# Loading the layers' weights after the head's, and reordering TensorE and VectorE in tiles 2 to 5 of a recommender head

## The chip, the cores and the metric

One NeuronCore of a Trainium2 chip. The metric is the device time of one execution in microseconds. Engines are written as in the profile: PE is TensorE (PEld its weight loads), DVE is VectorE, ACT is ScalarE, POOL is GpSimd, SP is SyncE, which here issues the plain DMAs.

## What is computed

For 2048 pairs (user, item):

```python
all_embed = concatenate([users_emb_w[users], items_emb_w[items]], axis=1)   # 32 + 32 columns
h = relu(all_embed @ w1.T + b1)                                             # 128
h = relu(h @ w2.T + b2)                                                     # 128
head_in = concatenate([one_hot(items, 1250), h], axis=1)                    # 1250 + 128
return sigmoid(head_in @ w_head.T + b_head)                                 # 2048 x 1250, float32
```

The one-hot part of the product is a row lookup: row `item` of the transposed head. The kernel gathers that row together with the item's embedding.

## The kernel before, in words

The 2048 pairs are 16 tiles of 128, one pair a partition. For each tile POOL issues two indirect DMAs: `item_gather(t)` (L174) brings 32 + 1250 float32 for each item (656 KB a tile), `user_gather(t)` (L181) brings 32 float32 for each user (16 KB a tile). Both count on `s_rows[t]`. The order on POOL is item t+1, then user t; from tile 4 on, `item_gather(t)` first waits until tile t-4 has landed. No gather waits for any arithmetic.

For each tile DVE rounds the 64 embedding columns to float32r (`split_emb`, L229) and writes the rest beside them (L231). PE transposes the pair (`transpose`, L346) into `ps_x`, DVE copies that to `embT` (`copy_embT`, L235), PE runs layer 1 (L351, L352), ACT the relu (L304), PE layer 2 (L361), ACT two relus (`h2T_hi`, L308, and `h2T_f`, L313), DVE the difference `h2T_lo` (`split_h2`, L239). The head for one tile is four passes over 1250 columns in three matmuls each (`one_pass`, L365): the bias pass, hi x hi, hi x lo and the lo pass (`lo_pass`, lo x hi), all summed in `acc[t % 2]` in PSUM. DVE adds the gathered rows in two halves (`add_part(t, 0)` and `add_part(t, 1)`, L252), ACT takes the sigmoid of each half (L318) and SP stores it (L160, 320 KB a half).

The order on each engine is written out by hand. PE's round for tile t is: bias pass of t (after `s_sum` says that tile t-2 was added), layer 1 of t+1, hi x hi and hi x lo of t, layer 2 of t+1, transpose of t+2, lo pass of t. For tiles 2 to 13 this is a loop over pairs of tiles. DVE's round is: add half 0 of t-1, `split_h2(t)`, `split_emb(t+2)`, add half 1 of t-1, `copy_embT(t+2)`.

At the start, SP asks for the pairs (L152), the 640 KB of hidden head weights `w_hid_f` (L153), layer 1's weights `w1T_f` twice, 32 KB each (L155), and layer 2's `w2T_sb`, 64 KB (L156). ACT rounds the head's weights in three chunks (L299) and copies the float32 values into `acc[1]` (L300), and DVE takes their difference (`split_hidden`, L221). DVE splits `w1T_f` in two passes (L212, L214). PE runs warm-up matmuls (L416) in the gaps. Tiles 0 and 1 have an order of their own (L255 to L270 on DVE, L426 to L454 on PE): `bank_hi(0, 0)` (L395, L399) stands right ahead of `transpose(1)`, and `bias_pass(1)` waits until all three chunks of `split_hidden` are done.

Of the kernel before, what the change touches and what calls it, by code (L numbers as in the profile page):

```python
# [6 lines left out]
BANK = 512  # L7
SLOTS = 2
IN_FLIGHT = 4
WARM = 3  # L10
WARM_SHORT = (4, 3)
HALVED = tuple(range(1, 14))
# [3 lines left out]
ALU = mybir.AluOpType  # L16
ACT = mybir.ActivationFunctionType
F32 = mybir.dt.float32
# [4 lines left out]
def rec_head_kernel(nc, pairs, user_rows, item_rows, w1T, b1, w2T, b2, w_hiddenT, b_head, out):  # L23
# [9 lines left out]
    TILES = B // P  # L33
    LAST = TILES - 1
# [10 lines left out]
    def parts_until(t):  # L45

        return sum(len(p) for p in parts[:t + 1])
# [3 lines left out]
        return sum(BANKS for u in range(t + 1) if u not in HALVED)  # L51

    assert B % P == 0 and H1 == P and H2 == P and 2 * K1 == P and item_rows.shape[1] == ITEM_ROW
    assert TILES > IN_FLIGHT and LAST % 2 == 1

    assert all(parts_until(t) == 2 * t + 3 for t in range(LAST - 1))

# [4 lines left out]
    with ExitStack() as ctx:  # L62
# [12 lines left out]
        w1T_f = sb("w1T_f", [2 * K1, H1], F32)  # L75
        w1T_hi = sb("w1T_hi", [2 * K1, H1], F32R)
        w1T_lo = sb("w1T_lo", [2 * K1, H1], F32R)
        w2T_sb = sb("w2T_sb", [H1, H2], F32)
        b12_rows = sb("b12_rows", [2, P], F32)
        b12_sb = sb("b12_sb", [P, 2], F32)  # L80
# [6 lines left out]
        bias_parts = sb("bias_parts", [P, N], F32R)  # L87
        bias_sel = sb("bias_sel", [P, P], F32R)
# [12 lines left out]
        ps_h = psum("ps_h", [P, BANK], F32)  # L101

        s_idx = sem("s_idx")
        s_w1 = sem("s_w1")
        s_w2 = sem("s_w2")
        s_b12 = sem("s_b12")
        s_b12_T = sem("s_b12_T")
# [42 lines left out]
        @block.sync  # L150
        def _(sp):
            sp.dma_start(idx[:], pairs_v).then_inc(s_idx, 16)  # L152
            sp.dma_start(w_hid_f[:], w_hiddenT).then_inc(s_hidden, 16)  # L153
            for half in range(2):
                sp.dma_start(w1T_f[half * K1:(half + 1) * K1, :], w1T).then_inc(s_w1, 16)  # L155
            sp.dma_start(w2T_sb[:], w2T).then_inc(s_w2, 16)  # L156
            for t in range(TILES):
                for i, (c, n) in enumerate(stores[t][:-1] if t == LAST else stores[t]):
                    sp.wait_ge(s_prob, parts_until(t) if t in STORED_WHOLE else parts_until(t - 1) + i + 1)
                    sp.dma_start(out_v[:, t * N + c:t * N + c + n], logits(t, c, n)).then_inc(s_out, 16)  # L160
            sp.wait_ge(s_out, 16 * sum(len(s) for s in stores))
# [31 lines left out]
        @block.vector  # L193
        def _(dve):
            nc.vector.memset(ident[:], 0.0).then_inc(s_zero, 1)
            nc.vector.memset(warm_pe[:], 0.0).then_inc(s_warm_pe, 1)  # L196
            nc.vector.memset(warm[:], 0.0).then_inc(s_const, 1)
            nc.vector.memset(bias_sel[:].bitcast(F32), 0.0).then_inc(s_const, 1)
            nc.vector.memset(bias_parts[:].bitcast(F32), 0.0).then_inc(s_const, 1)
            dve.wait_ge(s_const, 3)  # L200
            nc.vector.memset(bias_sel[0:1, :].bitcast(F32), 1.0).then_inc(s_const, 1)
            nc.vector.memset(bias_sel[LO_ROW:LO_ROW + 1, :].bitcast(F32), 1.0).then_inc(s_const, 1)
            dve.wait_ge(s_bhead, 32)
            nc.vector.tensor_copy(bias_hi[LO_ROW:LO_ROW + 1, :], bias_f[LO_ROW:LO_ROW + 1, :]).then_inc(s_bias_hi, 1)
            dve.wait_ge(s_bias_hi, 1)
            nc.vector.tensor_tensor(bias_parts[LO_ROW:LO_ROW + 1, :], bias_f[LO_ROW:LO_ROW + 1, :],
                                    bias_hi[LO_ROW:LO_ROW + 1, :].bitcast(F32),
                                    ALU.subtract).then_inc(s_bias_lo_row, 1)
            dve.wait_ge(s_b12_T, 1)
            nc.vector.tensor_copy(b12_sb[:], ps_h[:, 0:2]).then_inc(s_b12_sb, 1)  # L210
            dve.wait_ge(s_w1, 32)
            nc.vector.tensor_copy(w1T_hi[:], w1T_f[:]).then_inc(s_w1_parts, 1)  # L212
            dve.wait_ge(s_w1_parts, 1)
            nc.vector.tensor_tensor(w1T_lo[:], w1T_f[:], w1T_hi[:].bitcast(F32), ALU.subtract).then_inc(s_w1_parts, 1)  # L214

            def split_hidden(i):

                c, n = chunks[i]
                dve.wait_ge(s_hid_hi, i + 1)
                dve.wait_ge(s_hid_f, i + 1)  # L220
                nc.vector.tensor_tensor(w_hid_lo[:, c:c + n], acc[1][:, c:c + n], w_hid_hi[:, c:c + n].bitcast(F32),  # L221
                                        ALU.subtract).then_inc(s_hid_lo, 1)

            def split_emb(t):
                dve.wait_ge(s_rows[t], 32)
                if t >= 1:

                    dve.wait_ge(s_xT, t)
                nc.vector.tensor_copy(emb[:, 0:K1].bitcast(F32R), embedding(t)).then_inc(s_emb_hi, 1)  # L229
                dve.wait_ge(s_emb_hi, t + 1)  # L230
                nc.vector.tensor_tensor(emb[:, K1:2 * K1], embedding(t), emb[:, 0:K1], ALU.subtract).then_inc(s_emb, 1)  # L231

            def copy_embT(t):
                dve.wait_ge(s_xT, t + 1)
                nc.vector.tensor_copy(embT[:], ps_x[:, 0:P]).then_inc(s_embT, 1)  # L235

            def split_h2(t):
                dve.wait_ge(s_h2, t + 1)
                nc.vector.tensor_tensor(h2T_lo[t % SLOTS][:], h2T_f[:], h2T_hi[t % SLOTS][:].bitcast(F32),  # L239
                                        ALU.subtract).then_inc(s_h2_lo, 1)  # L240

            def add_rows(t):
                for i in range(len(parts[t])):
                    add_part(t, i)

            def add_part(t, i):
                c, n = parts[t][i]
                if t in HALVED:
                    dve.wait_ge(s_acc, t)
                else:  # L250
                    dve.wait_ge(s_bank_acc, banks_until(t - 1) + i + 1)
                nc.vector.tensor_tensor(logits(t, c, n), acc[t % SLOTS][:, c:c + n], logits(t, c, n),  # L252
                                        ALU.add).then_inc(s_sum, 1)

            split_hidden(0)  # L255
            split_emb(0)
            copy_embT(0)
            split_hidden(1)
            split_hidden(2)
            split_emb(1)  # L260
            split_h2(0)
            copy_embT(1)
            add_part(0, 0)
            split_emb(2)
            add_part(0, 1)
            copy_embT(2)
            split_h2(1)
            add_part(0, 2)
            split_emb(3)
            copy_embT(3)  # L270
            for t in range(2, LAST - 1):
                add_part(t - 1, 0)
                split_h2(t)
                split_emb(t + 2)
                add_part(t - 1, 1)
                copy_embT(t + 2)
            add_part(LAST - 2, 0)
            split_h2(LAST - 1)
            add_part(LAST - 2, 1)
            split_h2(LAST)  # L280
            add_rows(LAST - 1)
            add_rows(LAST)
# [60 lines left out]
        def _(pe):  # L343
            def transpose(t):
                pe.wait_ge(s_emb, t + 1)
                nc.tensor.transpose(ps_x[:, 0:P], emb[:], ident[:]).then_inc(s_xT, 1)  # L346
# [7 lines left out]
            def next_layer_1(t):  # L354

                pe.wait_ge(s_h2, t)
                layer_1(t)

            def layer_2(t, sums=second_layer(1)):
                pe.wait_ge(s_h1, t + 1)  # L360
                nc.tensor.matmul(sums, w2T_sb[:], h1T[:], start=True, stop=True).then_inc(s_l2, 1)  # L361

            def one_pass(s, h, w, first, end, banks=chunks):
                for c, n in banks:
                    last = nc.tensor.matmul(acc[s][:, c:c + n], h, w[:, c:c + n], start=first, stop=end)  # L365
                return last
# [7 lines left out]
            def hi_pass(t, s):  # L374
                pe.wait_ge(s_h2_hi, t + 1)
                one_pass(s, h2T_hi[s][:], w_hid_hi, False, False)

            def hi_lo_pass(s):
                one_pass(s, h2T_hi[s][:], w_hid_lo, False, False)

            def lo_pass(t, s):
                pe.wait_ge(s_h2_lo, t + 1)
                one_pass(s, h2T_lo[s][:], w_hid_hi, False, True).then_inc(s_acc, 1)
# [69 lines left out]
            transpose(3)  # L453
            lo_pass(1, 1)  # L454

            with pe.Fori(1, LAST // 2) as i:
                for s in range(SLOTS):
                    t = 2 * i + s

                    pe.wait_ge(s_sum, 4 * i + (2 * s - 1))  # L460
                    one_pass(s, bias_sel[:], bias_parts, True, False)
                    next_layer_1(t + 1)
                    hi_pass(t, s)
                    hi_lo_pass(s)
                    layer_2(t + 1)
                    transpose(t + 2)
                    lo_pass(t, s)
# [41 lines left out]
```

## Time and profile before

| | us |
|---|---|
| median of 3 runs | 66.25 (66.15 to 67.66) |
| the profiled execution's own time | 67.07 |
| its span (first to last instruction) | 65.3 |
| PE busy | 56.5 (87%) |
| DVE busy | 45.4 (70%) |
| ACT busy | 42.0 (64%) |
| POOL busy | 31.4 (48%) |
| DMA | 21.84 MB, mean 335 GB/s |

The trace's clock starts at the first instruction, and its times run to 65.3; 1.8 us of the execution lie outside of it. A row of the timeline reads: start, duration, engine (SPq is a DMA issue on SP), line, operation, output <- input, shapes, count, and in brackets the idle time of that engine just before with what ended it. The granted TensorE clock was 1.00 in every slice (that is 2.4 GHz; the lower level, 1.2 GHz, would stand as 0.50).

### The profile page before, as it was taken

The page shows a single profiled execution, that of the slowest core. Times are in us where ns is not written, and L with a number is a line of the kernel's source. Part 1 is how long each engine was busy: PE and PEld are TensorE (multiplying, and loading weights), DVE is VectorE, ACT ScalarE, POOL GpSimd, SP SyncE. Part 2 cuts the span into 40 slices and gives each one's busy share as a digit, 9 for nine tenths or more (in the row PEclk, how much of TensorE's full clock was granted, in tenths as well). Part 3 has the DMA queues.
Part 4 walks back from the last instruction along what each step waited for, and adds up shares of the span by engine and source line. Part 5 has one row for each costly group of instructions (what it writes and reads, how often), then busy time and mean ns, then how long its engine had stood idle before and what let it go on. Part 6 is the DMA issues. An engine that isn't in the chain of part 4 may idle for free.

```text
span 65.3 us, 991 instructions
## 1 busy us (share of the span) xinstructions
PE 56.5 (87%) x299; PEld 44.7 (69%) x299; DVE 45.4 (70%) x114; ACT 42.0 (64%) x92; POOL 31.4 (48%) x37
## 2 busy tenths in 40 slices
PE   0999999849999998998799999999999999999000
PEld 0442688437788877886688888888888888788000
DVE  4886466057939859692988988879888887988400
ACT  0696902305866767677577687878768787979600
POOL 2388768868867877780768655787000000000000
PEclk9999999999999999999999999999999999999999
DMA  0698988999999999999999999999999999888980
GB/s 0 93 363 232 273 297 324 312 288 345 242 364 342 381 335 301 344 410 409 407 403 386 399 413 412 423 402 421 402 411 399 417 386 403 325 314 335 369 296 8
DMA packets 8027, 21.84 MB, mean 335 GB/s; under 512 B 1236, under 2 KB 2134, under 8 KB 8024
## 3 DMA queue, kind: packets, MB, share of 16 engines
q0 software_dynamic: 2816, 10.77, 46.7%
q1 hardware_dynamic: 5056, 10.91, 44.5%
q10 hardware_dynamic: 152, 0.13, 0.7%
q8 instruction: 1, 0.02, 0.1%
q14 instruction: 2, 0.02, 0.1%
HBM read 11.56 MB, written 10.24 MB: 334 GB/s over the span
## 4 chain that ended last, share of the span: by engine, by line
PE 44%; POOL 24%; DMA 14%; issue 8%; DVE 2%; ACT 1%
PE acc L365 30%; POOL rows L174 14%; DMA rows<-user_rows,idx 11%; POOL rows L181 11%; PE ps_h L361 3%; DMA idx<-pairs 3%; PE ps_x L346 2%; PE acc L395 2%; PE acc L389 2%; PE acc L405 2%; PE acc L399 2%; PE ps_h L352 2%; ACT rows L318 1%; DVE rows L252 1%; PE ps_h L351 1%
## 5 line engine op out<-in xcount | busy, mean ns | idle before, releaser
L252 DVE TENSOR_TENSOR rows<-acc,rows 128x625 f32<-128x625 f32 (+2 forms) x35 | 25.9, 748 | 3.3 <-PE acc L365 2.7
L318 ACT ACTIVATE rows<-rows 128x625 f32<-128x625 f32 (+2 forms) x35 | 23.5, 677 | 1.8 <-DVE rows L252 1.6
L174 POOL DMA_INDIRECT rows<-item_rows,idx x16 | 15.4, 963 | 8.2 <-DMA rows<-user_rows,idx 4.3
L181 POOL DMA_INDIRECT rows<-user_rows,idx x16 | 15.5, 971 | 4.9 <-issue 4.9
L304 ACT ACTIVATE h1T<-ps_h,b_sb 128x128 f32<-128x128 f32 x16 | 5.9, 367 | 8.9 <-PE ps_h L352 8.9
L365 PE MATMUL acc<-bias_parts,bias_sel 128*128 128x512 f32 (+1 forms) x42 | 10.7, 362 | 0.0
L365 PE MATMUL acc<-w_hid_hi,h2T_lo 128*128 128x512 f32 (+1 forms) x39 | 10.7, 381 | 0.0
L365 PE MATMUL acc<-w_hid_hi,h2T_hi 128*128 128x512 f32 (+1 forms) x39 | 10.2, 370 | 0.0
L416 PE MATMUL acc<-warm_pe 128*128 128x128 f32 (+1 forms) x26 | 8.3, 471 | 1.6 <-DVE warm_pe L196 1.6
L365 PE MATMUL acc<-w_hid_lo,h2T_hi 128*128 128x512 f32 (+1 forms) x39 | 9.6, 355 | 0.0
L308 ACT ACTIVATE h2T_hi<-ps_h,b_sb 128x128 fp32r<-128x128 f32 x15 | 5.5, 366 | 5.6 <-PE ps_h L361 5.5
L365 PEld LDWEIGHTS acc<-bias_parts,bias_sel 128*128 128x128 f32 x42 | 6.8, 189 | 1.4
L229 DVE CAST emb<-rows 128x64 fp32r<-128x64 f32 x16 | 3.3, 207 | 6.2 <-DMA rows<-user_rows,idx 6.0
L365 PEld LDWEIGHTS acc<-w_hid_lo,h2T_hi 128*128 128x128 f32 x39 | 6.3, 189 | 1.0
L416 PEld LDWEIGHTS acc<-warm_pe 128*128 128x128 f32 x26 | 4.4, 232 | 3.7 <-issue 2.1
L365 PEld LDWEIGHTS acc<-w_hid_hi,h2T_lo 128*128 128x128 f32 x39 | 6.5, 193 | 0.6
L365 PEld LDWEIGHTS acc<-w_hid_hi,h2T_hi 128*128 128x128 f32 x39 | 6.4, 190 | 0.8 <-ACT h2T_hi L308 0.2
L346 PE MATMUL ps_x<-ident,emb 128*128 128x128 f32 x16 | 4.6, 289 | 2.4 <-DVE emb L231 2.2
L235 DVE CAST embT<-ps_x 128x128 fp32r<-128x128 f32 x16 | 4.6, 286 | 2.4 <-PE ps_x L346 2.3
L361 PE MATMUL ps_h<-h1T,w2T_sb 128*128 128x128 f32 x30 | 6.2, 287 | 0.0
L313 ACT ACTIVATE h2T_f<-ps_h,b_sb 128x128 f32<-128x128 f32 x15 | 5.4, 360 | 0.0
L361 PEld LDWEIGHTS ps_h<-h1T,w2T_sb 128*128 128x128 f32 x30 | 4.5, 189 | 1.2 <-ACT h1T L304 0.4
(44 smaller groups left out, 58.6 us busy)
## 6 DMA issues: line engine op xcount, KB each, us to landing
probs<-rows SPq DMA_DIRECT2D x20, 312.5 KB, 7.4
probs<-rows SPq DMA_DIRECT2D x3, 625.0 KB, 5.6
probs<-rows SPq DMA_DIRECT2D x6, 256.0 KB, 2.9
w_hid_f<-w_hiddenT SPq DMA_DIRECT2D x1, 625.0 KB, 4.4
rows<-item_rows,idx POOLq DMA_INDIRECT x16, 7.0
rows<-user_rows,idx POOLq DMA_INDIRECT x16, 6.4
probs<-rows SPq DMA_DIRECT2D x2, 113.0 KB, 4.2
probs<-rows ACTq DMA_DIRECT2D x1, 113.0 KB, 3.1
```

What stands on the lines that cost most here:

```text
L174: nc.gpsimd.indirect_dma_start(out=rows[:, at + UD:at + ROW], out_offset=None, in_=item_rows, in_offset=bass.IndirectOffsetOnAxis(ap=idx[: ...
L181: nc.gpsimd.indirect_dma_start(out=rows[:, at:at + UD], out_offset=None, in_=user_rows, in_offset=bass.IndirectOffsetOnAxis(ap=idx[:, 2 * ...
L235: nc.vector.tensor_copy(embT[:], ps_x[:, 0:P]).then_inc(s_embT, 1)
L252: nc.vector.tensor_tensor(logits(t, c, n), acc[t % SLOTS][:, c:c + n], logits(t, c, n), ALU.add).then_inc(s_sum, 1)
L304: nc.scalar.activation(h1T[:], ps_h[:, 0:P], ACT.Relu, bias=b12_sb[:, 0:1]).then_inc(s_h1, 1)
L308: nc.scalar.activation(h2T_hi[t % SLOTS][:], second_layer(t), ACT.Relu, bias=b12_sb[:, 1:2]).then_inc(s_h2_hi, 1)
L313: nc.scalar.activation(h2T_f[:], second_layer(t), ACT.Relu, bias=b12_sb[:, 1:2]).then_inc(s_h2, 1)
L318: nc.scalar.activation(logits(t, c, n), logits(t, c, n), ACT.Sigmoid).then_inc(s_prob, 1)
L346: nc.tensor.transpose(ps_x[:, 0:P], emb[:], ident[:]).then_inc(s_xT, 1)
L361: nc.tensor.matmul(sums, w2T_sb[:], h1T[:], start=True, stop=True).then_inc(s_l2, 1)
L365: last = nc.tensor.matmul(acc[s][:, c:c + n], h, w[:, c:c + n], start=first, stop=end)
L416: nc.tensor.matmul(acc[0][:, 0:cols], warm_pe[:, 0:P], warm_pe[:, 0:cols], start=True, stop=True)
```

## The change

SP waits for `s_hidden` (the landing of `w_hid_f`) before it issues the loads of `w1T_f` and `w2T_sb`. On DVE `split_hidden(0)` moves ahead of the copy of the two layer biases, and the split of `w1T_f` moves behind `split_emb(0)`, still ahead of `copy_embT(0)`. For tiles 2 to 5 (`EARLY = 6`), PE runs the lo pass of t ahead of the transpose of t+2, and DVE runs the second half's add of t-1 ahead of `split_emb(t+2)`. These four rounds are written out on PE, and the loop starts at tile 6 with its old order.

```diff
--- before.py
+++ after.py
@@ -7,6 +7,7 @@
 BANK = 512
 SLOTS = 2
 IN_FLIGHT = 4
+EARLY = 6
 WARM = 3
 WARM_SHORT = (4, 3)
 HALVED = tuple(range(1, 14))
@@ -51,7 +52,7 @@
         return sum(BANKS for u in range(t + 1) if u not in HALVED)
 
     assert B % P == 0 and H1 == P and H2 == P and 2 * K1 == P and item_rows.shape[1] == ITEM_ROW
-    assert TILES > IN_FLIGHT and LAST % 2 == 1
+    assert TILES > IN_FLIGHT and LAST % 2 == 1 and EARLY % SLOTS == 0
 
     assert all(parts_until(t) == 2 * t + 3 for t in range(LAST - 1))
 
@@ -151,6 +152,8 @@
         def _(sp):
             sp.dma_start(idx[:], pairs_v).then_inc(s_idx, 16)
             sp.dma_start(w_hid_f[:], w_hiddenT).then_inc(s_hidden, 16)
+
+            sp.wait_ge(s_hidden, 16)
             for half in range(2):
                 sp.dma_start(w1T_f[half * K1:(half + 1) * K1, :], w1T).then_inc(s_w1, 16)
             sp.dma_start(w2T_sb[:], w2T).then_inc(s_w2, 16)
@@ -206,13 +209,6 @@
             nc.vector.tensor_tensor(bias_parts[LO_ROW:LO_ROW + 1, :], bias_f[LO_ROW:LO_ROW + 1, :],
                                     bias_hi[LO_ROW:LO_ROW + 1, :].bitcast(F32),
                                     ALU.subtract).then_inc(s_bias_lo_row, 1)
-            dve.wait_ge(s_b12_T, 1)
-            nc.vector.tensor_copy(b12_sb[:], ps_h[:, 0:2]).then_inc(s_b12_sb, 1)
-            dve.wait_ge(s_w1, 32)
-            nc.vector.tensor_copy(w1T_hi[:], w1T_f[:]).then_inc(s_w1_parts, 1)
-            dve.wait_ge(s_w1_parts, 1)
-            nc.vector.tensor_tensor(w1T_lo[:], w1T_f[:], w1T_hi[:].bitcast(F32), ALU.subtract).then_inc(s_w1_parts, 1)
-
             def split_hidden(i):
 
                 c, n = chunks[i]
@@ -220,6 +216,10 @@
                 dve.wait_ge(s_hid_f, i + 1)
                 nc.vector.tensor_tensor(w_hid_lo[:, c:c + n], acc[1][:, c:c + n], w_hid_hi[:, c:c + n].bitcast(F32),
                                         ALU.subtract).then_inc(s_hid_lo, 1)
+
+            split_hidden(0)
+            dve.wait_ge(s_b12_T, 1)
+            nc.vector.tensor_copy(b12_sb[:], ps_h[:, 0:2]).then_inc(s_b12_sb, 1)
 
             def split_emb(t):
                 dve.wait_ge(s_rows[t], 32)
@@ -252,8 +252,11 @@
                 nc.vector.tensor_tensor(logits(t, c, n), acc[t % SLOTS][:, c:c + n], logits(t, c, n),
                                         ALU.add).then_inc(s_sum, 1)
 
-            split_hidden(0)
             split_emb(0)
+            dve.wait_ge(s_w1, 32)
+            nc.vector.tensor_copy(w1T_hi[:], w1T_f[:]).then_inc(s_w1_parts, 1)
+            dve.wait_ge(s_w1_parts, 1)
+            nc.vector.tensor_tensor(w1T_lo[:], w1T_f[:], w1T_hi[:].bitcast(F32), ALU.subtract).then_inc(s_w1_parts, 1)
             copy_embT(0)
             split_hidden(1)
             split_hidden(2)
@@ -268,7 +271,13 @@
             add_part(0, 2)
             split_emb(3)
             copy_embT(3)
-            for t in range(2, LAST - 1):
+            for t in range(2, EARLY):
+                add_part(t - 1, 0)
+                split_h2(t)
+                add_part(t - 1, 1)
+                split_emb(t + 2)
+                copy_embT(t + 2)
+            for t in range(EARLY, LAST - 1):
                 add_part(t - 1, 0)
                 split_h2(t)
                 split_emb(t + 2)
@@ -453,7 +462,17 @@
             transpose(3)
             lo_pass(1, 1)
 
-            with pe.Fori(1, LAST // 2) as i:
+            for t in range(2, EARLY):
+                s = t % SLOTS
+                pe.wait_ge(s_sum, parts_until(t - SLOTS))
+                one_pass(s, bias_sel[:], bias_parts, True, False)
+                next_layer_1(t + 1)
+                hi_pass(t, s)
+                hi_lo_pass(s)
+                layer_2(t + 1)
+                lo_pass(t, s)
+                transpose(t + 2)
+            with pe.Fori(EARLY // 2, LAST // 2) as i:
                 for s in range(SLOTS):
                     t = 2 * i + s
 
```

## Rows read from the trace of the kernel before

**Rows 1.** Page, the chain that ended last, shares of the span by engine.
```profile
PE 44%; POOL 24%; DMA 14%; issue 8%; DVE 2%; ACT 1%
```

**Rows 2.** The same chain in order of time: start us, us, what.
```profile
23.37 7.47 DMA rows<-user_rows,idx
...
34.56 0.11 PE ps_x L346
34.67 1.15 PE acc L365 x6
```

**Rows 3.** Timeline of the weight loads of PE's transposes (tiles 4, 5, 7, 8, 10).
```profile
21.23 0.14 PEld L346 LDWEIGHTS ps_x<-ident,emb 128*128 128x128 f32 x1
...
24.65 0.14 PEld L346 LDWEIGHTS ps_x<-ident,emb 128*128 128x128 f32 x1 [0.49 <-DVE emb L231]
...
31.41 0.14 PEld L346 LDWEIGHTS ps_x<-ident,emb 128*128 128x128 f32 x1 [0.84 <-DVE emb L231]
...
34.29 0.14 PEld L346 LDWEIGHTS ps_x<-ident,emb 128*128 128x128 f32 x1
...
40.00 0.14 PEld L346 LDWEIGHTS ps_x<-ident,emb 128*128 128x128 f32 x1
```

**Rows 4.** Timeline of DVE's first embedding pass (tiles 5, 7, 8, 10).
```profile
23.92 0.42 DVE L229 CAST emb<-rows 128x64 fp32r<-128x64 f32 x1 [0.69 <-DMA rows<-user_rows,idx]
...
30.86 0.20 DVE L229 CAST emb<-rows 128x64 fp32r<-128x64 f32 x1 [1.30 <-DMA rows<-user_rows,idx]
...
33.62 0.20 DVE L229 CAST emb<-rows 128x64 fp32r<-128x64 f32 x1 [0.26 <-DMA rows<-user_rows,idx]
...
39.37 0.20 DVE L229 CAST emb<-rows 128x64 fp32r<-128x64 f32 x1 [0.22 <-DMA rows<-user_rows,idx]
```

**Rows 5.** Timeline of the start: the head's weights landed, then SP's issues.
```profile
5.60 0.63 ACT L299 ACTIVATE w_hid_hi<-w_hid_f 128x512 fp32r<-128x512 f32 x1 [0.58 <-DMA w_hid_f<-w_hiddenT]
...
1.65 1.20 SPq L155 DMA_DIRECT2D w1T_f<-w1T  x2
...
2.89 0.59 SPq L156 DMA_DIRECT2D w2T_sb<-w2T  x1
```

**Rows 6.** DMA issues: KB each, median us from issue to landing.
```profile
w1T_f<-w1T SPq DMA_DIRECT2D x2, 32.0 KB, 3.7
w2T_sb<-w2T SPq DMA_DIRECT2D x1, 64.0 KB, 5.1
```

**Rows 7.** Timeline of tile 0 and of the wait for tile 1.
```profile
7.77 0.29 DVE L214 TENSOR_TENSOR w1T_lo<-w1T_f,w1T_hi 128x128 fp32r<-128x128 f32 x1
...
9.66 0.29 DVE L235 CAST embT<-ps_x 128x128 fp32r<-128x128 f32 x1 [0.42 <-PE ps_x L346]
...
10.10 0.30 PE L351 MATMUL ps_h<-embT,w1T_hi 128*128 128x128 f32 x1
...
11.11 0.46 PE L361 MATMUL ps_x<-h1T,w2T_sb 128*128 128x128 f32 x2
...
12.37 0.39 PE L399 MATMUL acc<-w_hid_lo,h2T_hi 128*128 128x512 f32 x1
...
13.43 0.20 DVE L229 CAST emb<-rows 128x64 fp32r<-128x64 f32 x1 [2.58 <-DMA rows<-user_rows,idx]
...
14.03 0.30 PE L346 MATMUL ps_x<-ident,emb 128*128 128x128 f32 x1 [1.28 <-DVE emb L231]
```

**Rows 8.** The stores' line: us from issue to landing, over 31 stores.
```profile
DMA to landing us min/median/max: 2.5/6.4/9.7
```

**Rows 9.** Timeline, the second half's add of tile 4.
```profile
31.28 0.80 DVE L252 TENSOR_TENSOR rows<-acc,rows 128x625 f32<-128x625 f32 x1
```

**Rows 10.** Windows: busy us of PE, PEld, DVE, ACT, POOL (instructions), granted clock, DMA share, GB/s.
```profile
12.00:14.00 2.00, 0.75 (x4) 0.30 (x2) 0.53 (x3) 0.24 (x1) 1.57 (x2) 1.00 0.93 316
14.00:16.30 2.30, 2.27 (x12) 1.82 (x12) 1.53 (x6) 0.92 (x3) 1.69 (x3) 1.00 0.91 316
...
31.40:34.30 2.90, 2.89 (x17) 2.47 (x18) 2.52 (x7) 1.73 (x4) 2.02 (x3) 1.00 1.02 405
```

## The prediction

> **What bounds the kernel now.** I read the chain of work that ended last, first by engine and then in order of time, and the timeline of the places where it changes hands. The chain is PE's for 44% of the span, POOL's for 24%, a DMA's for 14% [rows 1]. In order of time it runs down POOL's issues of gathers to the user gather of tile 7, issued at 23.37, waits 7.47 us for its landing, and from then on is PE without a gap to the end [rows 2]. So two things bound the kernel: up to 31 us the arrival of gathered rows, after it the length of PE's round. The length stands in the transposes' weight loads: from tile 8 (34.29) to tile 10 (40.00) is two rounds, 2.855 us each [rows 3]. From tile 4 (21.23) to tile 8 (34.29) are four rounds in 13.06 us, where four undisturbed ones would take 11.42: 1.64 us are lost there [rows 3]. The losses are visible as PE waiting for the embedding pass, 0.49 us for tile 5 and 0.84 for tile 7 [rows 3], and that pass waited for a DMA, 0.69 and 1.30 us [rows 4].
>
> The reader should see one more thing in rows 4: tiles 8 and 10, which cost PE nothing, also waited for their rows, 0.26 and 0.22 us. Behind the last stall, PE is only just behind the landings. From the pass that a landing releases to the transpose it takes 0.55 us (30.86 to 31.41) [rows 3, 4]. Tile 8 landed by 33.62, so its transpose could have begun at 34.17 and did at 34.29: room of 0.12. Tile 10 landed by 39.37, could have begun at 39.92 and did at 40.00: room of 0.08 [rows 3, 4]. And the gathers wait for earlier landings, never for arithmetic, so an earlier PE doesn't make the rows come sooner.
>
> **The weights asked for later.** The head's weights had landed at 5.60, and from then SP would issue. The two loads of w1T take 1.20 us to issue and w2T follows 1.24 us behind the first (1.65 to 2.89) [rows 5]: w1T's second at about 6.2, w2T at about 6.85. Landing took 3.7 us for w1T and 5.1 for w2T [rows 6], partly behind the head's weights, in future beside the gathers. I take the same times: w1T at 9.9, w2T at 11.95. The bounds are 2.5 and 9.7, the quickest and slowest store [rows 8]: w1T between 8.7 and 15.9, w2T between 9.35 and 16.55.
>
> What covers it is the wait for tile 1. Its rows let DVE go at 13.43 after 2.58 us idle, and PE's transpose at 14.03 after 1.28 us idle [rows 7]. Behind w1T's landing stand two split passes of at most 0.29 each and the copy, 0.29, and 0.15 to layer 1 (9.95 to 10.10); from layer 1 (10.10) to the end of the last matmul ahead of transpose 1 (12.37 + 0.39) it was 2.66 [rows 7]. So w1T may land by 14.03 - 2.66 - 0.15 - 0.87 = 10.35 for nothing. Layer 2 began at 11.11 [rows 7] and may slip by the same 1.28: w2T may land by 12.39. By my values both fit, with about 0.4 us to spare. Queued behind the waiting DVE instruction are the copy of the transposed tile and two splits of head weights, and bias pass 1 on PE waits for those; they lie within the same 2.58 us of DVE's idle time. Beyond these points each microsecond delays tiles 1 to 4, and that isn't the end's loss either before the stalls of tiles 5 to 7 are used up, 1.64 us, and the 0.58 of the next part. SP itself has nothing queued but stores, whose first waits for tile 0's sigmoid. The gain is nothing: what ends the wait there is tile 1's rows, and the change removes no byte ahead of them. The other moves on DVE at the start lie in idle time too.
>
> **The lo pass ahead of the transpose.** It adds nothing; it is worth what PE would have stood idle, up to a lo pass. Six matmuls, a lo and a bias pass, take 1.15 us on the chain [rows 2], one pass 0.575. For tile 7 the transpose starts at 31.41 as before, for its rows are no earlier, but the lo pass of tile 5 is done by then: the following work comes 0.575 earlier. The cost: between transpose and layer 1 only a bias pass is left. The transpose takes 0.30, and from the copy's start to layer 1 it is 0.44 [rows 7], 0.74 with nothing for the semaphores, against 0.11 + 0.575 = 0.685 that PE's stream takes for the transpose and the bias pass [rows 2]. That is 0.06 us a round where no rows are late, at most twice ahead of tile 7, and PE waits for tile 7's rows anyway. I cost it at zero; if that cover were gone it would be 0.06 x 4 = 0.24. PE's code grows by the four rounds that are written out. The trace shows no price for that: at the loop's own turn between tiles 8 and 10 nothing was lost [rows 3]. I take nothing; a fetch of code as long as the quickest landing, 2.5 us [rows 8], would be the upper bound, and ahead of tile 7 it would still lie within what C, below, counts as cover, but for 0.3.
>
> **Both adds ahead of the split.** Where rows are late, the second add no longer stands behind them: tile 4's (31.28) can start earlier by the 1.30 us that DVE idled ahead of it [rows 4, 9], and tile 2's by 0.69 for the same reason. In return the copy waits for a transpose that comes a lo pass later, and the next first add stands behind it: some 0.3 us later, the transpose's length [rows 7]. No wait of PE follows, since a bias pass needs the tile two back. What does follow is that 320 KB of stores come up to 1.3 us earlier, into a stretch where the DMA engines are full (share 1.02, 405 GB/s [rows 10]), while tiles 7 and 8 are under way. If every such byte went ahead of the gathers, they would land 320/405 = 0.79 us later; if none did, or if the earlier store left the engines freer behind it, not at all or even sooner. I take nothing: by the time tile 10 lands, which leaves PE the least room, both kernels have asked for the same stores.
>
> **The sum.** From tile 7 on PE is 0.575 ahead. Tile 8's rows leave 0.12 of it, tile 10's 0.08; contention, the weights, the code and the round without late rows are costed at nothing. That is a gain of 0.1 us, with 0.6 gained and 0.7 lost (0.79 less 0.1) as the ends. Against the profiled execution's 67.07 it gives 66.97. The runs' median is 0.82 below that execution, and the same 0.1 off it gives 66.15.
>
> **The rivals.**
> A, the gain stays: landings of tiles 8 and 10 are scattered from run to run, and where they aren't the bound the 0.575 holds, 65.65; if PE's whole loss of 1.64 went, 64.6. For it: only two tiles leave so little room. Against: nothing makes rows come sooner. Chance 0.22, of which 0.04 beyond 2%.
> B, contention: each store byte that comes earlier takes the place of a gather's byte, and tiles 7 and 8 land 0.4 to 0.79 later; less the 0.1 of room that is 66.55 to 66.95. For it: the share of 1.02 [rows 10], and that a 16 KB gather took 7.47 us [rows 2], which can't be its own transfer at 405 GB/s: it waits its turn. Against it: the backlog of tile 7's rows was built up before 27 us, where the stores move least. Chance 0.18. The Trainium skill, "DMA: Bandwidth & Descriptors", section "Queues, rings and completion order", has each DMA engine serve the queues that have work in turn, packet by packet; by that rule a store that is there earlier takes turns from the gathers at once, and the gain of 0.1 would turn into this loss. The long landing agrees with it.
> C, slower by a wait in place of another: w1T or w2T lands late. It decides from 10.35 and 12.39 plus 2.2 us (1.64 + 0.58), so from a landing of 12.6 and 14.6. At the upper bounds, 15.9 and 16.55, it costs 3.3 and 2.0: 69.5 or 68.2. For it: DMA share 0.93 in that stretch [rows 10]. Against: w2T landed in 5.1 us issued at 2.89, with gathers already under way [rows 5, 6]. Chance 0.06, of which 0.04 over 2%.
> D, PE's clock: PE stands idle for w1T ahead of layer 1, and the granted clock falls to 1.2 GHz. Then the matmuls of 14.0 to 16.3, 2.27 us busy [rows 10], double, and those of a second such stretch: 4.5 less the 2.2 of cover, 68.5. Against: with 0.75 us busy in 2.00 the clock stayed at 1.00 [rows 10]. The Trainium skill, "TensorE: Matmul & The Clock Gate", section "Part 1: The HAM clock gate", says that an idle array is set to half its clock; by that rule a long wait for w1T would do it. Chance 0.02.
> E, that the change does nothing of what it says can't be told from the forecast by time: the weights stay hidden and the landings stay where they are. Both have 0.52 together.
>
> **The numbers.** Forecast 66.15, chance 0.52, spread 65.9 to 66.5. Two per cent of 66.25 is 1.3 us, about what a measurement of this kernel can tell from no change; it lies at 64.9 and 67.6. Faster by over that: 0.04 of A. Slower: 0.04 of C, 0.02 of D and 0.01 for B's end: 0.07. Within: 0.89. The range takes in the forecast, A down to 65.4 and B to its end: 65.4 to 67.0, with some 0.1 left out below and 0.08 above.
>
> **What would show it.** Right: w1T's split ends by 10.4; tile 1's embedding pass still waits for its rows near 13.4; PE's wait for tile 5 gone; tile 7's transpose still released by rows near 31, with layer 1 following 0.8 us behind its start; and a new PE wait for tile 8 or 10. Wrong: landings of tiles 7 and 8 moved by over 0.3 us either way, PE waiting for h1T or w1T's parts before 14 us with the transpose of tile 1 later than 14.1, or layer 1 waiting for the copy in each of the four rounds. The forecast fails above all if the landings of rows aren't fixed by the DMA engines' load as I assume.

## The result and the profile after

In this comparison the changed kernel was slower. The ratio of its time to that of the kernel before is 1.0136, with a 95% interval of 1.0079 to 1.0193; the medians of ten executions each are 67.57 us (66.84 to 68.37) after and 67.12 us (66.15 to 68.49) before. (The ratios in this document take only the executions within 1.5% of the quickest of their kernel, for the last comparison 4 of 13; medians, means and counts take all.) The forecast was 66.15, within 65.4 to 67.0. The difference is small against the scatter of one kernel's executions, which is over 2 us; later comparisons of the same kernel gave +0.69 and +0.14 us in the median, the last of them with a ratio under 1.

The two profiled executions alone would have told the opposite: 66.89 us after (span 65.1) against 67.07 before. So their difference is read first, and then comes the question how typical they are. The weight loads of PE's transposes for tiles 3 to 8 of the kernel after, in the timeline:

```profile
18.65 0.14 PEld L355 LDWEIGHTS ps_x<-ident,emb 128*128 128x128 f32 x1
22.09 0.14 PEld L355 LDWEIGHTS ps_x<-ident,emb 128*128 128x128 f32 x1
25.09 0.14 PEld L355 LDWEIGHTS ps_x<-ident,emb 128*128 128x128 f32 x1
28.07 0.14 PEld L355 LDWEIGHTS ps_x<-ident,emb 128*128 128x128 f32 x1
31.06 0.14 PEld L355 LDWEIGHTS ps_x<-ident,emb 128*128 128x128 f32 x1
34.17 0.14 PEld L355 LDWEIGHTS ps_x<-ident,emb 128*128 128x128 f32 x1 [0.69 <-DVE emb L231]
```

The waits for tiles 5 and 7 are gone, but the rounds from tile 4 to 7 last 3.00, 2.98 and 2.99 us, not 2.855. Tile 8's transpose is now the one that waits, and stands at 34.17 against 34.29 [rows 3]: 0.12 us earlier, just the room that tile 8's rows left. Its embedding pass in DVE's timeline says the same:

```profile
33.63 0.20 DVE L229 CAST emb<-rows 128x64 fp32r<-128x64 f32 x1 [0.95 <-DMA rows<-user_rows,idx]
```

So does the chain that ended last, in order of time:

```profile
25.91 7.70 DMA rows<-user_rows,idx
...
34.17 0.33 PE ps_x L355
```

The embedding pass of tile 8 starts where it did, 33.62 in rows 4. The chain hands over one tile later than in rows 2.

The start of the kernel after, in the timeline:

```profile
5.14 1.16 SPq L158 DMA_DIRECT2D w1T_f<-w1T  x2
...
11.11 0.49 PE L370 MATMUL ps_x<-h1T,w2T_sb 128*128 128x128 f32 x2 [0.53 <-DMA w2T_sb<-w2T]
...
13.72 0.20 DVE L229 CAST emb<-rows 128x64 fp32r<-128x64 f32 x1 [3.43 <-DMA rows<-user_rows,idx]
...
14.33 0.31 PE L355 MATMUL ps_x<-ident,emb 128*128 128x128 f32 x1 [1.54 <-DVE emb L231]
```

The head's weights are there at 5.14 instead of 5.60 [rows 5], and tile 0's work moves ahead with them; then PE waits 0.53 us for w2T and 1.54 us for tile 1, where it had waited 1.28 [rows 7]. The earlier start is worth nothing, and PE has more idle time ahead of tile 1. Tile 1's rows came later too: its embedding pass began at 13.72 instead of 13.43 [rows 7]. The prediction had said that the change removes no byte ahead of them; but the 128 KB of w1T and w2T now move closer to them, and whether that is the cause is not shown. In six of the seven traces with deferred weights that pass began between 13.71 and 13.84 (13.29 in the seventh), in the eleven others between 13.00 and 14.32, half of them by 13.43.

Four theories came out of this. R: the longer rounds cost 4 x 0.145 = 0.58 us, and ordinary executions have fewer late rows to set against it. W: the deferred weights, or tile 1's rows behind them, come too late. C: PE's added idle time lets TensorE's granted clock fall in more executions. A: the earlier adds and their stores cost through later landings.

### The profile page after: what moved, and what is told of

Read it like the earlier page. It is cut to its first block, busy times and chain, and to the rows that moved or that the text cites. A ratio compares the mean times of both kernels' runs of the same rounds, so it can differ in the third digit from the quotient of the medians.

```text
span 65.1 us, 977 instructions
## 1 busy us (share of the span) xinstructions
PE 56.0 (86%) x299; PEld 44.4 (68%) x299; DVE 45.0 (69%) x114; ACT 41.7 (64%) x92; POOL 31.3 (48%) x37
## 4 chain that ended last, share of the span: by engine, by line
PE 40%; POOL 27%; DMA 15%; issue 9%; DVE 2%; ACT 1%
PE acc L374 26%; POOL rows L177 15%; POOL rows L184 12%; DMA rows<-user_rows,idx 12%; PE ps_h L370 3%; DMA idx<-pairs 3%; PE ps_x L355 2%; PE acc L404 2%; PE acc L398 2%; PE acc L414 2%; PE acc L408 2%; ACT rows L327 1%; PE ps_h L361 1%; DVE rows L252 1%; PE ps_h L360 1%
```

## Experiments

**One part at a time.** First the start alone (SP's wait and DVE's new order there).

> Only the start of the change: the layers' weights asked for after the head's landed, with DVE's new order at the start; tiles 2 to 13 as before. Theory R (the round's length): w1T and w2T are hidden by the wait for tile 1, so ratio to before 1.000 to 1.004. Rival W (the weights): the slowdown of 1.36% is here; the deferred loads share the DMA engines with the gathers of tiles 0 and 1, tile 1's rows land 0.3 us later and PE waits for w2T, so ratio 1.008 to 1.014.

Measured: 1.0018 (0.9952 to 1.0084), as R expects; only the upper end touches what W expects. Tile 1's later rows cost no time that shows. Then the tiles' part alone.

> Only the other part: lo pass ahead of the transpose and both adds ahead of the split in tiles 2 to 5; the loads and DVE's start as before. Theory R: four rounds last 2.99 us in place of 2.855, 0.55 us, so ratio 1.006 to 1.010, and the transposes of tiles 4 to 7 stand 2.95 to 3.0 us apart. Rival W: 0.998 to 1.002.

Measured: 1.0092 (1.0028 to 1.0157), as R expects, though the medians are only 0.1 us apart, 67.14 against 67.04 us. The round in the timeline of this kernel:

```profile
21.97 0.27 PE L353 MATMUL ps_x<-ident,emb 128*128 128x128 f32 x1
...
22.00 0.81 PE L372 MATMUL acc<-bias_parts,bias_sel 128*128 128x512 f32 x3
...
22.28 0.29 DVE L236 CAST embT<-ps_x 128x128 fp32r<-128x128 f32 x1 [0.60 <-PE ps_x L353]
...
22.69 0.19 PEld L358 LDWEIGHTS ps_h<-embT,w1T_hi 128*128 128x128 f32 x1 [0.18 <-issue]
22.72 0.30 PE L358 MATMUL ps_h<-embT,w1T_hi 128*128 128x128 f32 x1
```

DVE had been idle 0.60 us and took the transposed tile the moment that it was there; the weight load of layer 1 on PE still stood idle 0.18 us until 22.69. From the transpose's start to layer 1's weight load it is 0.72 us, to layer 1's matmul 0.75. The bias pass begins 0.03 us behind the transpose's start, at 22.00, and with its 0.575 layer 1's matmul could have begun at 22.575: it began 0.145 later. The transposes stand 3.0 us apart (21.86, 24.87, 27.87, 30.87).

Then PE's half alone, with DVE's order as before (the diff is shortened to what changes in a round):

```diff
                 layer_2(t + 1)
-                transpose(t + 2)
                 lo_pass(t, s)
+                transpose(t + 2)        # tiles 2 to 5, DVE unchanged
```

> Only PE's half of that part: lo pass ahead of the transpose in tiles 2 to 5, DVE in its old order (split of tile t+2 ahead of the second add), loads as before. Theory R: layer 1 waits for the copy of the transposed tile, which has only a bias pass to hide behind; DVE's order does not matter, so the same as the whole tiles' part, 1.006 to 1.010. Rival A (the adds): the second add and its store coming earlier are what costs, through landings; then this run is 1.000 and the rounds stay at 2.855.

Measured: 1.001 (0.995 to 1.007). The interval reaches only theory R's lower end, and 1.000 was what A expected. A had also expected rounds of 2.855 us, and they are as long as R says (below). The means of all executions, 66.82 us here and 66.97 for the whole tiles' part, don't tell the two kernels apart, so the time leaves room for A beside R. The trace also shows what the moved adds are good for. With DVE's old order a late tile holds up the second add, and PE's bias pass waits for that:

```profile
24.48 0.20 DVE L230 CAST emb<-rows 128x64 fp32r<-128x64 f32 x1 [1.09 <-DMA rows<-user_rows,idx]
...
25.75 0.53 PEld L366 LDWEIGHTS acc<-bias_parts,bias_sel 128*128 128x128 f32 x3 [0.58 <-DVE rows L253]
```

Its undisturbed round (28.51 to 31.50) took 2.99 us, so DVE's order has no part in the length of the round.

**The kernel before again.**

> The kernel before, unchanged, for a second trace of it. Both theories: ratio 1.000 within its interval. If theory R holds, this trace shows how much the stalls for late rows vary from one execution to another (1.64 us in the one on which the prediction rests); a stall well under that means that the change had little to win in an ordinary execution. If it is again 1.6 us or over, the prediction's gain must have been given back elsewhere.

Measured: 0.9951 (0.987 to 1.0032), its profiled execution 66.24 us:

```profile
18.45 0.14 PEld L346 LDWEIGHTS ps_x<-ident,emb 128*128 128x128 f32 x1
21.72 0.14 PEld L346 LDWEIGHTS ps_x<-ident,emb 128*128 128x128 f32 x1 [0.34 <-DVE emb L231]
...
33.40 0.14 PEld L346 LDWEIGHTS ps_x<-ident,emb 128*128 128x128 f32 x1
```

Five rounds in 14.95 us, where 5 x 2.855 is 14.27: 0.68 us lost to late rows, against 1.64 in the trace on which the prediction rests. How late rows are changes by a microsecond from one execution to the next. Where they cost 0.68 us there is about as much to win as the rounds cost.

**The price without late rows.** To take the lateness away, of each part of tiles 0 to 9 only 128 columns are stored:

```diff
+                    n = 128 if t < 10 else n
                     sp.dma_start(out_v[:, t * N + c:t * N + c + n], logits(t, c, n)).then_inc(s_out, 16)
```

> The kernel before, but of each part of tiles 0 to 9 only 128 columns are stored, so that the DMA engines have room and rows should come in time. It prices the lateness of rows: 0.4 to 1.6 us faster than before if late rows are the loss ahead of 34 us (ratio 0.976 to 0.994), and the transposes of tiles 3 to 9 stand 2.855 us apart without a wait. If they are still late, the gathers' own bytes set their landing, not the stores.

> The tiles' part of the change with the same shortened stores. With no late rows nothing can be gained by the lo pass ahead of the transpose, so its price stands bare. Theory R: slower than light_before by 4 rounds x 0.14 us = 0.55 us, 0.8% of the time, the transposes 3.0 us apart up to tile 7. Rival A (the adds and their earlier stores cost through landings): with light stores no difference, under 0.2 us.

Measured: 0.9852 (0.9767 to 0.9938) and 0.9847 (0.9793 to 0.9901), the medians 67.14 and 66.13 us. That looks like a verdict against R, but these two don't compare well: 4 of 6 executions of the first and 2 of 6 of the second had a mean granted clock under 0.968. In the first one's trace tile 1's rows were late (its embedding pass began at 14.32), PE was busy 0.38 us between 12 and 14, and the granted clock was 0.52 and 0.63 between 16 and 20 us. The transposes of tiles 3 to 8 already show the price: 14.26 us without the tiles' part (20.36 to 34.62), 14.78 with it (18.23 to 33.01). The pair was run again with a filler, 4 unneeded 128-column matmuls into an unused part of `ps_x` ahead of the transpose of tile 1 (the comment says what `filler` issues):

```diff
+            filler(4)      # 4 x matmul(ps_x[:, 2 * P:3 * P], warm_pe[:, 0:P], warm_pe[:, 0:P])
             transpose(1)
```

> The kernel before with of each part of tiles 0 to 9 only 128 columns stored, and with 4 unneeded matmuls ahead of the transpose of tile 1: neither late rows nor a fall of the clock are left. A narrow baseline: transposes of tiles 3 to 8 in 14.27 us, low clocks at most 1 of 12, ratio to before 0.975 to 0.985.

> The tiles' part of the change under the same two conditions. Theory R: its bare price of 0.5 to 0.6 us over light_before_filled, in the median of all executions; transposes of tiles 3 to 8 in 14.8 us. If the two don't differ, the longer rounds are absorbed behind them and don't explain the loss.

Measured: medians of 65.13 us (64.90 to 65.92) and 65.92 us (65.48 to 66.45), six executions each, none with a clock under 0.968: 0.79 us apart; the means, 65.26 and 65.97, 0.71, with a 95% interval of 0.23 to 1.18. The ratios to before are 0.9800 (0.971 to 0.989) and 0.9885 (0.9795 to 0.9975). The weight loads of the transposes of tiles 3 and 8 in the first's timeline:

```profile
18.11 0.14 PEld L347 LDWEIGHTS ps_x<-ident,emb 128*128 128x128 f32 x1
...
32.38 0.14 PEld L347 LDWEIGHTS ps_x<-ident,emb 128*128 128x128 f32 x1
```

The same in the second's:

```profile
19.04 0.14 PEld L354 LDWEIGHTS ps_x<-ident,emb 128*128 128x128 f32 x1 [0.26 <-DVE emb L233]
...
33.77 0.14 PEld L354 LDWEIGHTS ps_x<-ident,emb 128*128 128x128 f32 x1
```

14.27 us against 14.73. With hardly a late row in these rounds, the tiles' part costs about half a microsecond in the trace and 0.7 to 0.8 in the time. The two traces are 1.4 us apart at the end; the other 0.93 us arose ahead of tile 3, before any changed round, where tile 0's rows came late in the second (its transpose at 9.94 instead of 9.07). So 0.5 us is what can be put down to the rounds. That they have this price is shown, and A alone doesn't explain the loss: with light stores it had expected under 0.2. Whether A adds something with full stores is not shown.

**Another place for layer 1.** If layer 1 waits for the copy, 0.21 us more cover should end the wait:

```diff
-                next_layer_1(t + 1)
-                hi_pass(t, s)
+                pe.wait_ge(s_h2, t + 1)
+                one_pass(s, h2T_hi[s][:], w_hid_hi, False, False, chunks[:1])
+                layer_1(t + 1)
+                one_pass(s, h2T_hi[s][:], w_hid_hi, False, False, chunks[1:])
```

> The kernel after, with layer 1 of tile t+1 behind the first 512-column matmul of the hi x hi pass in tiles 2 to 5, so that the copy of the transposed tile has 0.21 us more to hide behind. Theory R: the rounds go back to 2.86 us while the protection against late rows stays; 0.5 us faster than after_again, ratio to before 0.997 to 1.003. If the round stays at 3.0 us, the copy isn't what layer 1 waits for; if the rounds are 2.86 and the time isn't better, the landings of rows take the gain back.

Measured: 1.0048 (0.9999 to 1.0097). The rounds did go back, to 2.86, 2.87 and 2.91 us:

```profile
22.78 0.14 PEld L355 LDWEIGHTS ps_x<-ident,emb 128*128 128x128 f32 x1
25.64 0.14 PEld L355 LDWEIGHTS ps_x<-ident,emb 128*128 128x128 f32 x1
28.51 0.14 PEld L355 LDWEIGHTS ps_x<-ident,emb 128*128 128x128 f32 x1
31.42 0.14 PEld L355 LDWEIGHTS ps_x<-ident,emb 128*128 128x128 f32 x1
```

So layer 1 did wait for the copy. The time is above what was expected, and only 0.32 us under the kernel after beside it (67.60 against 67.92). This kernel has the change's start, and 4 of its 12 executions a mean clock under 0.968; that the rest belongs to this is argued, not shown.

**The clock.** The kernel after, beside the last three:

> The kernel after, unchanged, beside the others on one chip. Theory R plus nothing for the weights: 1.006 to 1.010. Rival S (the two parts add up to more, or TensorE's clock falls in more executions because PE has two waits ahead of tile 1): again 1.012 to 1.015, and several executions with a mean granted clock under 0.967.

Measured: a median of 67.92 against 67.23 us; 5 of 6 executions had a mean clock under 0.968; with one execution left over, there is no ratio. In its trace PE's busy time was 0.57 us between 12 and 14 us, and the granted clock was 0.81, 0.50 and 0.84 in the three windows of 2 us from 14 to 20. The start alone, again:

> The start of the change alone, a second time, on the chip of these runs. Theory C: its share of executions with a mean clock under 0.968 is that of the kernel after, 3 to 6 of 12, and its median is 0.2 to 0.5 us over that of the kernel before. Theory R alone: clocks and median as before, ratio 1.000 to 1.004.

Measured: 1.0004 (0.9923 to 1.0086), the median 67.57 against 67.41 us, 4 of 13 under 0.968. The median is 0.16 us over before, short of C's 0.2 to 0.5, the share of low clocks is as C expects. Its profiled execution, 68.88 us, shows what can happen. DVE and PE in its timeline:

```profile
11.31 0.23 DVE L257 CAST w1T_hi<-w1T_f 128x128 fp32r<-128x128 f32 x1 [2.12 <-DMA w1T_f<-w1T]
...
12.21 0.45 PE L354 MATMUL ps_h<-embT,w1T_hi 128*128 128x128 f32 x1 [1.97 <-DVE embT L235]
```

Then windows of 2 us: length, PE's busy time (instructions), granted clock, DMA share and GB/s:

```profile
8.00:10.00 2.00, 0.98 (x10) 1.00 0.85 254
10.00:12.00 2.00, 0.24 (x3) 0.89 0.99 370
12.00:14.00 2.00, 1.79 (x6) 0.50 1.05 384
14.00:16.00 2.00, 2.00 (x8) 0.50 0.95 330
16.00:18.00 2.00, 2.00 (x8) 0.50 0.93 264
18.00:20.00 2.00, 1.76 (x10) 0.90 0.87 229
```

w1T's split could begin only at 11.31. PE was busy 0.24 us in two, and the granted clock then stood at 0.50, that is 1.2 GHz, for 6 us. The weight load of tile 1's transpose came at 15.76 instead of 14.00 and tile 8's at 35.56 instead of 34.29, although from tile 3 to tile 8 PE waited for no row. The Trainium skill, "TensorE: Matmul & The Clock Gate", section "Part 1: The HAM clock gate", says that an idle array is throttled to 1.2 GHz; the trace shows that level, behind two microseconds that were idle but for 0.24 us. Little work did not always lead to it: between 12 and 14 us PE was busy 0.57 us in the trace of after_again, where the clock fell, and 0.57 us in that of after_third, where it stayed at 1.00. Then the idle time was filled, in the kernel after with 2 such matmuls ahead of the wait for w2T and 4 ahead of tile 1's transpose, in the kernel before with the 4:

> The kernel after, with 2 unneeded 128-column matmuls ahead of the wait for w2T and 4 ahead of the transpose of tile 1 (0.26 us each, results read by nobody), in the time in which PE stands idle. Theory C (TensorE's clock): where PE is idle ahead of tile 1 the granted clock falls to 1.2 GHz for about 4 us in some executions (seen in after_again at 15 to 19 us), and the change makes that more frequent, 10 of 19 executions of it had a mean clock under 0.968 against some 7 of 64 of the kernel before. With PE kept busy none falls: at most 1 of 12 under 0.968, and the median is 0.3 to 0.5 us under that of the kernel after, ratio 1.006 to 1.010 (what the longer rounds cost remains). Rival: the clock has no part in it, the median is as after_again's and the share of low clocks too.

> The kernel before, with 4 unneeded 128-column matmuls ahead of the transpose of tile 1. Theory C: few executions of the kernel before have the low clock, so it wins 0 to 0.2 us in the median, ratio 0.996 to 1.001, none of 12 under 0.968. If the matmuls delay tile 1 (rows early), up to 0.3 us slower.

Measured: 0.9977 (0.9921 to 1.0034) and 0.9971 (0.9901 to 1.0041), medians 67.74 and 67.27 against 67.41 us; 1 of 12 under 0.968 in each. The falls are nearly gone, the time isn't better. For the kernel after the trace has a reason: where w1T is late (its split at 10.56, layer 1 at 11.46 after 1.11 us idle), the filler stands on the path, and tile 1's transpose came at 14.98 although its rows had been there since 13.84:

```profile
11.46 0.30 PE L360 MATMUL ps_h<-embT,w1T_hi 128*128 128x128 f32 x1 [1.11 <-DVE embT L235]
...
14.20 1.05 PE L429 MATMUL ps_x<-warm_pe 128*128 128x128 f32 x8
```

Last, the wait itself is taken away and the rest of the change left:

```diff
-            sp.wait_ge(s_hidden, 16)
```

> The kernel after, all but SP's wait: the layers' weights are asked for at once as in the kernel before, DVE's new order at the start and the tiles' part stay. Theory C with W (late w1T and w2T leave PE idle, and the clock falls): low clocks back to the share of the kernel before, 0 to 3 of 12 under 0.968, median 0.3 to 0.5 us under after_third, ratio 1.004 to 1.010. Rival: no difference to after_third, then the wait has no part in it and the whole loss is the tiles'.

> The kernel after once more beside these, since its share of executions with a low clock and its median are what the others are measured against: 3 to 8 of 12 under 0.968, ratio 1.007 to 1.014, median 0.5 to 0.9 us over before.

Measured: 1.0011 (0.9943 to 1.008) without the wait, 0.9937 (0.9863 to 1.0011) for the kernel after; the medians of all executions stand the other way round, 67.05 without the wait and 67.51 with it, beside 67.37 for the kernel before. Without the wait the median is 0.46 under after_third, as expected, but the means are alike, 67.50 and 67.44, and 2 of 12 executions under 0.968 against 4 of 13 tell little; the ratio is under what was expected. This pair doesn't show that the wait costs time. The kernel after missed its own: 0.14 us over before, not 0.5 or more. Executions with a mean granted clock under 0.968, all runs together:

| kernels | executions under 0.968 |
|---|---|
| layers' weights deferred, no filler (after, after again, after third, layer 1 later, start alone twice) | 25 of 69 |
| weights asked for at once, no filler (before, before again, tiles only, lo only, after without the wait, 6 each of the two light ones) | 26 of 164 |
| filler ahead of tile 1 | 2 of 42 |

The index is coarse, since the clock also falls at the end of an execution, where PE has little left to do (0.70 to 1.00 in the last 6 us of the traces). In the 18 traces it sorts rightly: the four executions with a mean of 0.96 or less are those whose clock was under 1.00 between 8 and 26 us (0.81 to 0.91), three of them with deferred weights; in the fourteen others it was 1.00 there, and the mean 0.973 or more. The share is higher with deferred weights in each of the four later comparisons too: 3 of 12, 9 of 18, 4 of 13 and 4 of 13, against 3 of 35, 1 of 17, 6 of 29 and 3 of 23 of the kernel before beside them. What goes with a fall: over all 32 recorded executions of the kernel after, the median was 67.16 us over the index and 67.88 under it. A share that is higher by 0.2 is then worth an estimated 0.1 to 0.2 us in the mean, which is too little for these times to show.

**A version to beat both.** The kernel before's start with the filler, and the tiles' part with layer 1 later:

> A candidate to beat both: start of the kernel before with the 4 unneeded matmuls, the tiles' part of the change (lo pass ahead of the transpose, both adds ahead of the split), and layer 1 behind the first hi x hi matmul in tiles 2 to 5. Rounds of 2.86 us and 0.575 us of protection against late rows: ratio 0.992 to 0.998. If landings of tiles 8 to 10 take it back, 0.998 to 1.002.

Measured: 1.0134 (1.0065 to 1.0202), six executions. It missed; the quickest of the six took 67.19 us. In its trace the rows of tiles 2, 3, 4 and 8 were late (transposes of tiles 2 to 4 at 16.08, 18.86 and 23.09). Why its rows were late was not found out, and theory A is not excluded here. No version was found that is clearly faster than the kernel before.

## Why the prediction was wrong

- **The bounds and the landings: right for the two profiled executions, by luck in part.** Tile 8's pass began where it had (33.63), and the change gained the 0.12 us at tile 8 that was read off rows 3 and 4. But in other traces with the tiles' part PE waited 0.68 us for tile 8 (without SP's wait), 0.17 (tiles' part alone) or not at all (after_third), so this room is no property of the kernel.
- **The round where no rows are late: mis-sized, and costed at nothing.** This is the step that failed. The prediction put 0.06 us a round, 0.74 of chain against 0.685 of cover, and cost it at zero since "PE waits for tile 7's rows anyway". The chain was right in size: 0.75 from the transpose's start to layer 1's matmul (21.97 to 22.72). The cover was too large: "0.11 + 0.575" counts 0.11 us of the transpose itself, which the chain's 0.30 holds already, and from the transpose's start there is 0.03 + 0.575. So the round is 0.145 us longer; the change's four rounds cost 0.5 us in the trace, and the time was 0.7 to 0.8 longer with light stores. Layer 1 waiting for the copy is a sign of being wrong that the prediction had named itself. In the profiled execution the price is hidden, as PE then waits 0.69 us for tile 8 anyway; in executions with fewer late rows it isn't.
- **The cover, 1.64 us of stalls: one execution's.** The second trace of the same kernel lost 0.68, and the rounds from tile 3 to 8 of weights_again lost nothing (21.29 to 35.56). A gain that depends on lateness was set against a price that doesn't. That the landings might not be fixed is what the prediction had itself called its weakest point.
- **The base.** 66.25 was the median of three executions. Over ten it was 67.12, over the later comparisons 67.04 to 67.41. The profiled execution's 67.07, which the prediction corrected down by 0.82, was the ordinary one in time, though not in its stalls. Of the 1.42 us between 66.15 and 67.57, 0.87 come from that, 0.45 from the change and 0.10 from the gain that was forecast.
- **The weights: the values near, the cover too thin.** w2T was forecast for 11.95 and PE took it at 11.11 and at 10.90 in two traces, sooner. w1T was forecast for 9.9 with a limit of 10.35. Its split began by 8.8 in three traces with deferred weights, but at 10.42, 10.44, 10.56 and 11.31 in the four others, each beyond the limit. What a landing beyond the limit does was rival C's and D's matter, and the two can belong together: late w1T, then idle PE, then half the clock, in two of these four traces. They were given 0.06 and 0.02; the low clock was there in 36% of the executions with deferred weights, though also in 16% of those without. Rival D's own price, 2.2 us of loss, was too high for most: the medians are 0.7 apart, and in the worst trace PE's last transpose came 1.4 us later than in the profiled execution of the kernel after (55.53 against 54.17).
- **Rival B, contention by earlier stores:** not seen, and not excluded as a small part. Tile 8's pass began at the same time in the two profiled executions, and light stores made the loss no smaller. The rule of the Trainium skill that the prediction set against the change ("DMA: Bandwidth & Descriptors", "Queues, rings and completion order") did not decide here.

What stays open is the size. Three comparisons gave the change +0.45, +0.69 and +0.14 us in the median (+0.37, +0.44 and +0.09 in the mean). The ratios of the first and the third, 1.0136 (1.0079 to 1.0193) and 0.9937 (0.9863 to 1.0011), don't even overlap, so the intervals don't cover what differs between comparisons. The bare price of the rounds is shown; how much of it ordinary late rows give back, how the first ratio divides between rounds and clock, and whether the kernel is slower by more than a few tenths of a microsecond isn't settled.

## What to carry to other kernels

A reordering that protects against a late input can shorten what hides the next latency on the path: count the whole chain of the moved operation, handovers included, against what is left beside it, both from the same start, so that the operation doesn't count as its own cover. Give the copy a matmul more if it isn't enough. Before a gain is built on a stall, look at a second execution: here the stalls changed by 1 us from one execution to the next, while the price of the rounds was there in each trace. Work asked for later because "there is idle time" can lengthen that idle time, and here executions with a low TensorE clock were then more frequent.

## What the runs showed of the hardware

From a transpose's start on PE to the weight load of the matmul that uses its copy by DVE, with both engines free, it took 0.72 us (21.97 to 22.69), of which the transpose is 0.27 and the copy 0.29: two handovers cost 0.16 in all. The granted clock fell from 1.00 to 0.50 where PE had been busy 0.24 of 2.00 us, and stayed there for 6 us, in which PE was busy 5.79, before it rose. With 0.57 us busy of 2.00 it fell in one trace and stayed at 1.00 in another. With a filler of 1.05 us ahead of tile 1, 5% of the executions had a low mean clock, against 16% and 36% without.
